# A graph layer's node stage with a feature-major copy of x, centring into PSUM, and row statistics split between VectorE and ScalarE

## The chip, the cores and the metric

One core of a Trainium2 chip. The metric is the device time of one execution in microseconds, the median of the runs.

## What is computed

There are 50,000 nodes with 512 features each (`x`, fp32), 12,500 edges (`src`, `dst`, sorted by `dst`) and a weight `w` of 512 rows by 1024 columns. In short:

```python
h = maximum(layernorm(x, axis=-1), 0)                 # eps 1e-5, no learned scale
mean = segment_sum(h[src], dst) / maximum(degree, 1)  # 0 for a node without edges
out = x + relu(concat([h, mean]) @ w.T)
```

## The kernel before

The work is cut into tiles of 128 rows. An **edge stage** of 98 tiles gathers `x[src]`, normalises, transposes, sums runs of equal `dst` by a scan, multiplies by one half of `w` and writes rows of a scratch array `edge_rows` to HBM. A **node stage** of 391 tiles (390 whole ones and one of 80 rows) normalises `x`, multiplies by the other half of `w`, adds the gathered edge row of each node that has one, applies ReLU and adds `x`. An fp32 product of good accuracy is made of three passes: each operand is split into a high part rounded to fp32r and a low remainder, and `product` (L1121) runs high by high, high by low and low by high over four chunks of 128 features, 12 matmuls of 512 columns for a tile. The splitting of the left operand costs one pass of ScalarE (high) and one of VectorE (low).

Nothing is planned at run time. Each engine has an order written out by hand, in `node_step(it, k)` of its block; tiles go in groups of U = 3, and a body of the loop covers 6 groups. What orders them are semaphores. A node tile `k` goes through these steps:

- SP (SyncE's queue) loads a group of three tiles of `x` into `xn`, six slots in a ring (`load_group`, L317), once the store that used the slot before has landed (L349).
- VectorE: `bn_stats` for each tile (L839), `bn_aggr` (L848); ScalarE: square root of the variance of a group (L582); VectorE: a Newton step on its reciprocal, six small operations that wait for one another (`chain_op`, L807 to L828), which end in scale and shift.
- ScalarE: `n_norm` (L593), `relu(scale * x + shift)` into `hn`; TensorE: `n_turn`, four transposes into `ps_t`, two banks (L1142); ScalarE: `n_high` (L610); VectorE: `n_low` (L1027).
- TensorE: the product into one of six banks `ps_y` (two own ones, and the edge stage's `ps_h` and `ps_a`; L1197).
- GpSimd (POOL): gathers the edge rows of the tile by an indirect DMA (L527), three tiles ahead.
- VectorE: `n_edge_part` (L1058), the gathered row times a 0/1 mask `has_edges`, plus the product, into `y`, three places; ScalarE: ReLU in place (L700); POOL: adds it to `x` in `xn` (L538); SP: stores a group (L358).

TensorE runs `n_turn(k+1)` and then the product of tile `k`, so the transposes of the next tile stand between two products. The last edge tiles already do the first steps of the first node tiles (lines with `e_left` or `left`). At the start, `w` is loaded row by row and transposed by TensorE (`turn_w`, L1097) through four banks, from which ScalarE and VectorE make `w_hi` and `w_lo`.

```python
                n_turn(it, k + 1)
                rows = n_rows(it, k)
                pe.wait_ge(n_lo, it * NB + k + 1)
                ...
                    pe.wait_ge(n_y, it * NB + (k - 6 + 1))
                product(ps_y[k % 6], h_hi[:, n_place(k), :, :], h_lo[:, n_place(k), :, :], 0, rows)
```

## Time and profile before

| | us |
|---|---|
| median of 3 runs (lowest, highest) | 1671.54 (1670.07, 1674.70) |
| the profiled execution, its span from first to last instruction | 1668.8 |
| TensorE busy | 1623.1 (97%) |
| VectorE busy | 1370.9 (82%) |
| GpSimd busy | 1156.7 (69%) |
| ScalarE busy | 957.0 (57%) |

The profiled execution has no time of its own beside the span; the median of the runs is 2.7 us above it, which is what lies around the first and the last instruction. The first 350 us are the edge stage, the rest is the node stage. Matmul busy time counts pipelined matmuls from start to end, so a busy TensorE is not one at its peak; distances from start to start say what an instruction really takes. Busy time of one engine is the union of its instructions, and neighbours on VectorE and ScalarE overlap a little.

### The profile page before, as it was taken

Reading aid. Unit: us, or ns where it says so; the run is one execution under the profiler, and the core shown is the slowest. Engines: PE = TensorE matmul, PEld = TensorE weight load, DVE = VectorE, ACT = ScalarE, POOL = GpSimd, SP = SyncE. Lnnn points to the kernel's source line nnn. Section 1 sums busy time; section 2 is a strip of 40 time slices with the busy share of each in tenths; the row PEclk is TensorE's granted clock in tenths of the full one; section 3 lists DMA queues with packets and bytes.
Section 4 is the critical chain, followed back from the end, with each engine's and each line's share of the span. In section 5 each row is a group of like instructions: output and inputs, shape, how many; then the busy total and the mean of one; then the engine's idle time right before and its main releaser. Section 6 shows DMA issues by size and latency. Waiting matters only on the chain.

```text
span 1668.8 us, 31409 instructions
## 1 busy us (share of the span) xinstructions
PE 1623.1 (97%) x7865; PEld 1292.1 (77%) x7865; DVE 1370.9 (82%) x3457; ACT 957.0 (57%) x1657; POOL 1156.7 (69%) x1221
## 2 busy tenths in 40 slices
PE   4999999999999999999999999999999999999997
PEld 3888888877777777777777777777777777777776
DVE  5999999978888878878877888777888887788785
ACT  2666666655555555555555555555555555555554
POOL 6677777537767777776777776777776777776775
PEclk8999999999999999999999999999999999999999
DMA  5677766835455554455555445455455555445442
GB/s 138 182 183 195 182 182 181 247 107 188 170 180 174 171 182 170 169 179 176 171 180 173 168 173 182 169 181 175 169 172 182 170 176 180 169 170 183 170 154 92
DMA packets 98031, 288.56 MB, mean 173 GB/s; under 512 B 32240, under 2 KB 32660, under 8 KB 98008
## 3 DMA queue, kind: packets, MB, share of 16 engines
q1 hardware_dynamic: 55576, 239.19, 40.7%
q0 software_dynamic: 42432, 49.12, 12.8%
q8 instruction: 9, 0.15, 0.0%
q14 instruction: 14, 0.11, 0.0%
HBM read 239.31 MB, written 128.39 MB: 220 GB/s over the span
## 4 chain that ended last, share of the span: by engine, by line
PE 40%; issue 19%; DVE 19%; ACT 10%; POOL 7%; DMA 1%; POOLq 1%; DVEq 1%; ACTq 0%; SPq 0%
PE ps_t L1142 9%; DVE n_small L818 7%; ACT hn L593 6%; DVE a_out L1058 4%; PE ps_a L1124 4%; PE ps_a L1125 4%; PE ps_a L1127 4%; PE ps_h L1127 4%; PE ps_h L1125 4%; PE ps_h L1124 4%; POOL slot_of_node L458 4%; ACT op_hi L610 4%; PE ps_y L1124 2%; POOL xe L454 2%; PE ps_y L1125 2%
## 5 line engine op out<-in xcount | busy, mean ns | idle before, releaser
L538 POOL TENSOR_TENSOR xn<-xn,a_out 128x512 f32<-128x512 f32 x391 | 502.9, 1286 | 310.4 <-ACT a_out L700 296.0
L610 ACT ACTIVATE op_hi<-ps_t 128x512 fp32r<-128x512 f32 x391 | 233.6, 597 | 438.9 <-PE ps_t L1142 437.4
L527 POOL DMA_INDIRECT xe<-edge_rows,node_idx x391 | 397.2, 1016 | 68.3 <-issue 39.0
L1124 PE MATMUL ps_a<-w_hi,op_hi 128*128 128x512 f32 x912 | 380.0, 417 | 2.1 <-DVE op_lo L942 2.1
L1125 PE MATMUL ps_a<-w_lo,op_hi 128*128 128x512 f32 x912 | 361.2, 396 | 0.0
L1027 DVE TENSOR_TENSOR op_lo<-ps_t,op_hi 128x512 fp32r<-128x512 f32 x391 | 268.9, 688 | 59.1 <-ACT op_hi L610 55.8
L593 ACT ACTIVATE hn<-xn,n_small 128x512 f32<-128x512 f32 x391 | 314.8, 805 | 1.3 <-DVE n_small L827 1.3
L700 ACT ACTIVATE a_out<-a_out 128x512 f32<-128x512 f32 x391 | 245.3, 627 | 116.1 <-DVE a_out L1058 115.5
L839 DVE BATCH_NORM_STATS2 n_bn<-xn 128x6 f32<-128x512 f32 x391 | 267.1, 684 | 0.0
L1142 PEld LDWEIGHTS ps_t<-ident,hn 128*128 128x128 f32 x1564 | 185.3, 141 | 105.3 <-ACT hn L593 56.1
L1142 PE MATMUL ps_t<-ident,hn 128*128 128x128 f32 x1564 | 241.6, 277 | 14.3 <-ACT hn L593 5.8
L1127 PE MATMUL ps_a<-w_hi,op_lo 128*128 128x512 f32 x912 | 250.5, 396 | 0.0
L1124 PE MATMUL ps_y<-w_hi,op_hi 128*128 128x512 f32 (+1 forms) x524 | 217.5, 415 | 0.0
L1124 PE MATMUL ps_h<-w_hi,op_hi 128*128 128x512 f32 x520 | 216.2, 416 | 0.0
L1125 PE MATMUL ps_y<-w_lo,op_hi 128*128 128x512 f32 (+1 forms) x524 | 207.1, 395 | 0.0
L1125 PE MATMUL ps_h<-w_lo,op_hi 128*128 128x512 f32 x520 | 205.4, 395 | 0.0
L1127 PEld LDWEIGHTS ps_a<-w_hi,op_lo 128*128 128x128 f32 x912 | 171.8, 188 | 42.2
L1124 PEld LDWEIGHTS ps_a<-w_hi,op_hi 128*128 128x128 f32 x912 | 172.2, 189 | 33.3 <-issue 2.5
L1125 PEld LDWEIGHTS ps_a<-w_lo,op_hi 128*128 128x128 f32 x912 | 172.8, 189 | 31.7
L1058 DVE SCALAR_TENSOR_TENSOR a_out<-xe,has_edges,ps_a 128x512 f32<-128x512 f32 x130 | 97.1, 747 | 93.2 <-PE ps_a L1127 67.4
L930 DVE TENSOR_TENSOR_SCAN agg<-goes_on,agg,ps_h 128x128 f32<-128x128 f32 x388 | 163.8, 464 | 1.6
L818 DVE SCALAR_TENSOR_TENSOR n_small<-n_mv,n_small 128x3 f32<-128x3 f32 x131 | 146.8, 1121 | 4.5
(102 smaller groups left out, 2087.1 us busy)
## 6 DMA issues: line engine op xcount, KB each, us to landing
xn<-x SPq DMA_DIRECT2D x130, 768.0 KB, 4.3
out<-xn SPq DMA_DIRECT2D x130, 768.0 KB, 3.3
edge_rows<-a_out SPq DMA_DIRECT2D x98, 256.0 KB, 3.7
xe<-edge_rows,node_idx POOLq DMA_INDIRECT x391, 3.9
d_all<-sorted_dst SPq DMA_DIRECT2D x16, 384.0 KB, 4.3
w_rows<-w SPq DMA_DIRECT2D x2, 1024.0 KB, 11.2
xe<-x,edge_idx POOLq DMA_INDIRECT x98, 4.8
slot_of_node<-edge_idx POOLq DMA_INDIRECT x98, 4.2
```

Source lines behind the costliest of these rows:

```text
L527: pool.indirect_dma_start(gathered[0:rows, r, :], None, a_dram, bass.IndirectOffsetOnAxis(node_idx[0:rows, (k // U) % 3, k % U:k % U + 1], 0),
L538: nc.gpsimd.tensor_tensor(place, place, y[0:rows, n_place(k), :], ALU.add).then_inc(n_added, 1)
L593: nc.scalar.activation(hn[0:rows, k % 3, :], xn[0:rows, g, k % U, :], ACT.Relu, bias=n_small[0:rows, g % 3, 5, k % U:k % U + 1], scale=n_s ...
L610: nc.scalar.activation(h_hi[:, n_place(k), :, 0:rows], ps_t[k % 2][:, :].rearrange("p (c n) -> p c n", c=FC)[:, :, 0:rows], ACT.Copy).then ...
L700: nc.scalar.activation(y[0:rows, n_place(k), :], y[0:rows, n_place(k), :], ACT.Relu).then_inc(n_relu, 1)
L818: nc.vector.scalar_tensor_tensor(out=vr, in0=var, scalar=EPS, in1=r0, op0=ALU.add, op1=ALU.mult).then_inc(count_sem, 1)
L839: nc.vector.bn_stats(n_bn[0:rows, g % 3, u, :], xn[0:rows, g, u, :]).then_inc(n_stats, 1)
L1027: nc.vector.tensor_tensor(h_lo[:, n_place(k), :, 0:rows], ps_t[k % 2][:, :].rearrange("p (c n) -> p c n", c=FC)[:, :, 0:rows], h_hi[:, n_p ...
L1124: nc.tensor.matmul(ps[0:rows, :], hi[:, c, 0:rows], w_hi[:, w0 + c, :], start=(c == 0), stop=False)
L1125: nc.tensor.matmul(ps[0:rows, :], hi[:, c, 0:rows], w_lo[:, w0 + c, :], start=False, stop=False)
L1127: last = nc.tensor.matmul(ps[0:rows, :], lo[:, c, 0:rows], w_hi[:, w0 + c, :], start=False, stop=(c == FC - 1))
L1142: last = nc.tensor.transpose(ps_t[k % 2][:, c * P:c * P + rows], hn[0:rows, k % 3, c * P:(c + 1) * P], ident[0:rows, 0:rows])
```

## The change

The host hands over two arrays in place of `w`: `wt`, which is `w` already in the order that TensorE wants, and `xt`, a second copy of `x` with features along partitions (0.79 MB for a group of 384 rows). The normalisation is reordered. With m and s the mean and the deviation of a row, relu((x - m) / s) is relu(x - m) / s, and 1/s is a positive number per row, which can be applied after the product. So:

- `n_norm`, `n_turn` and `turn_w` go. TensorE makes instead, once for a group, three transposes of a mean column broadcast over 128 columns, which leave the means of the group's rows on every partition (`n_mean_rows`, into `ps_m`).
- VectorE subtracts them from the feature-major copy, 1536 elements per partition in one instruction, into three banks of PSUM (`n_center`, `ps_c`). ScalarE's `n_high` and VectorE's `n_low` take the ReLU with them and work on 1536 elements, once for a group.
- ScalarE makes mean and variance of the third tile of each group by four instructions (`n_moments`); VectorE's `bn_stats` and `bn_aggr` handle the other two.
- The chain of small operations has one more reciprocal (s itself) and writes two of its values to PSUM; a further one multiplies the mask by s (`n_scale_step`). ScalarE's ReLU multiplies by 1/s.
- `ps_c` takes three banks and `ps_m` one, so `ps_y` has three in place of six. `xn` lies over `d_all`, an array of the edge stage. `x_turned` has three slots; `h_hi` and `h_lo` two of a group each.
- In each engine's order the steps stand at other places: see `node_step`. SP issues the load of `xt` behind that of `x`.

```diff
-        xn = sb("xn", [P, XR, U, F])
+        xn = d_all[:, 0:XR * U * F].bitcast(F32).rearrange("p (s u f) -> p s u f", s=XR, u=U)
+        x_turned = sb("x_turned", [P, 3, FC, GW])
+        h_hi = sb("h_hi", [P, 2, FC, GW], F32R)
+        h_lo = sb("h_lo", [P, 2, FC, GW], F32R)
...
-        hn = sb("hn", [P, 3, F])
+        n_turn = sb("n_turn", [P, F])
+        n_sum = sb("n_sum", [P, 2])
...
-        ps_t = [pb("ps_t0"), pb("ps_t1")]
-        ps_y = [pb("ps_y0"), pb("ps_y1"), *ps_h, *ps_a]
...
+        ps_c = ctx.enter_context(nc.psum_tensor("ps_c", [P, FC, GW], F32))
+        ps_m = pb("ps_m")
+        ps_y = [ps_h[0], ps_h[1], ps_a[0]]
+        n_root, n_std = ps_a[1][:, 0:U], ps_a[1][:, U:2 * U]
...
+            def load_turned(it, g):
...
+                sp.dma_start(x_turned[:, g % 3, :, 0:u * rows],
+                             xt[bass.ds(it * XR + g, 1), :, :, 0:u * rows].rearrange("a p c n -> p (a c) n")).then_inc(xt_loaded[g % 3], 16)
...
+                if g_inside(it, s + 3):
+                    sp.wait_ge(n_centered, it * XR + s + 1)
+                    load_turned(it, s + 3)
...
-                act.wait_ge(w_turned, n + 1)
-                nc.scalar.activation(w_hi[:, w_order[n], :], ps_w[n % 4][:, :], ACT.Copy).then_inc(w_hi_set, 1)
+                act.wait_ge(w_loaded[w_order[n] // FC], 16)
+                nc.scalar.activation(w_hi[:, w_order[n], :], w_rows[:, w_order[n], :], ACT.Copy).then_inc(w_hi_set, 1)
...
+            def n_moments(it, g):
+                if not g_inside(it, g) or isinstance(it, int) and it * XR + g == NG - 1:
...
+                place, mv = xn[:, g, U - 1, :], n_mv[:, g % 3, U - 1, :]
+                base = (it * XR + g) * 4
+                act.wait_ge(n_loaded[g], it * 16 + 16)
+                nc.scalar.activation(n_turn[:, :], place, ACT.Copy, scale=1.0 / F, accum_out=mv[:, 0:1]).then_inc(n_moment, 1)
+                act.wait_ge(n_moment, base + 1)
+                nc.scalar.activation(n_sum[:, 0:1], mv[:, 0:1], ACT.Copy, scale=-1.0).then_inc(n_moment, 1)
+                act.wait_ge(n_moment, base + 2)
+                nc.scalar.activation(n_turn[:, :], place, ACT.Square, bias=n_sum[:, 0:1],
+                                     accum_out=n_sum[:, 1:2]).then_inc(n_moment, 1)
+                act.wait_ge(n_moment, base + 3)
+                nc.scalar.activation(mv[:, 1:2], n_sum[:, 1:2], ACT.Copy, scale=1.0 / F).then_inc(n_moment, 1)
...
+                if rows == P:
+                    act.wait_ge(n_moment, (it * XR + g) * 4 + 4)
...
+            def n_high(it, g):
...
+                early = is_first(it) and g < 2
...
+                act.wait_ge(n_centered, it * XR + g + 1)
+                if not early:
+                    act.wait_ge(n_product, it * NB + (g - 1) * U)
+                nc.scalar.activation(h_hi[:, g % 2, :, 0:u * rows], ps_c[:, :, 0:u * rows], ACT.Relu).then_inc(n_hi, 1)
...
+                if left == 7:
+                    n_moments(0, 0)
+                elif left == 5:
                     n_sqrt(0, 0)
+                elif left == 4:
+                    n_moments(0, 1)
+                elif left == 3:
+                    n_high(0, 0)
                 elif left == 2:
-                    n_norm(0, 0)
-                elif left == 1:
-                    n_norm(0, 1)
-                    n_high(0, 0)
                     n_sqrt(0, 1)
             loop(act, TE, EB, edge_step, EB + 1)
                 rows = n_rows(it, k)
                 act.wait_ge(n_y, it * NB + k + 1)
-                nc.scalar.activation(y[0:rows, n_place(k), :], y[0:rows, n_place(k), :], ACT.Relu).then_inc(n_relu, 1)
+                nc.scalar.activation(y[0:rows, n_place(k), :], y[0:rows, n_place(k), :], ACT.Relu,
+                                     scale=n_small[0:rows, (k // U) % 3, 4, k % U:k % U + 1]).then_inc(n_relu, 1)
             def node_step(it, k):
-                norm_first = is_first(it) and k < U
-                n_high(it, k + 1)
-                if norm_first:
-                    n_norm(it, k + 2)
                 if not (is_first(it) and k == 0):
                     n_relu_step(it, k - 1)
-                if not norm_first:
-                    n_norm(it, k + 2)
+                if k % U == 0:
+                    n_high(it, k // U + 1)
+                if k % U == 1:
+                    n_moments(it, k // U + 2)
                 if k % U == U - 1:
                     n_sqrt(it, k // U + 2)
...
-                for v in range(U if rows == P else 1):
+                for v in range(U - 1 if rows == P else 1):
...
+            def n_root_step(it, g):
...
+                dve.wait_ge(n_sd, it * XR + g + 1)
+                nc.vector.reciprocal(n_root[0:rows, 0:u], n_small[0:rows, g % 3, 0, 0:u]).then_inc(n_chain, 1)
             def n_chain_step(it, g):
-                if isinstance(it, int) and it * NB + g * U >= NT:
...
                     return
                 it, g = later((it, g), XR, 0)
-                rows = n_rows(it, g * U)
-                u = U if rows == P else 1
-                dve.wait_ge(n_sd, (it * XR + g) + 1)
-                for n in range(CHAIN):
-                    chain_op(n, n_small[0:rows, g % 3, :, 0:u], n_mv[0:rows, g % 3, 0:u, :], n_chain,
-                             (it * XR + g) * CHAIN)
...
+                vr, q, c, r = (n_small[0:rows, g % 3, m, 0:u] for m in range(1, 5))
+                var, root, std = n_mv[0:rows, g % 3, 0:u, 1], n_root[0:rows, 0:u], n_std[0:rows, 0:u]
+                base = (it * XR + g) * CHAIN
+                dve.wait_ge(n_chain, base + 1)
+                nc.vector.scalar_tensor_tensor(out=vr, in0=var, scalar=EPS, in1=root, op0=ALU.add,
+                                               op1=ALU.mult).then_inc(n_chain, 1)
+                dve.wait_ge(n_chain, base + 2)
+                nc.vector.tensor_tensor(q, vr, root, ALU.mult).then_inc(n_chain, 1)
+                dve.wait_ge(n_chain, base + 3)
+                nc.vector.tensor_scalar(c, q, -0.5, 1.5, ALU.mult, ALU.add).then_inc(n_chain, 1)
+                dve.wait_ge(n_chain, base + 4)
+                nc.vector.tensor_tensor(r, c, root, ALU.mult).then_inc(n_chain, 1)
+                dve.wait_ge(n_chain, base + 5)
+                nc.vector.reciprocal(std, r).then_inc(n_chain, 1)
+            def n_scale_step(it, g):
...
+                dve.wait_ge(n_chain, (it * XR + g + 1) * CHAIN)
+                nc.vector.tensor_tensor(n_small[0:rows, g % 3, 5, 0:u], has_edges[0:rows, bass.ds((it * XR + g) * U, u)],
+                                        n_std[0:rows, 0:u], ALU.mult).then_inc(n_scale, 1)
+            def n_center(it, g):
...
+                dve.wait_ge(n_means, it * XR + g + 1)
+                dve.wait_ge(xt_loaded[g % 3], (it * 2 + g // 3) * 16 + 16)
+                means = ps_m[:, 0:u * rows].unsqueeze(1).to_broadcast([P, FC, u * rows])
+                nc.vector.tensor_tensor(ps_c[:, :, 0:u * rows], x_turned[:, g % 3, :, 0:u * rows], means,
+                                        ALU.subtract).then_inc(n_centered, 1)
+            def n_low(it, g):
...
+                dve.wait_ge(n_hi, it * XR + g + 1)
+                nc.vector.scalar_tensor_tensor(out=h_lo[:, g % 2, :, 0:u * rows], in0=ps_c[:, :, 0:u * rows], scalar=0.0,
+                                               in1=h_hi[:, g % 2, :, 0:u * rows].bitcast(F32), op0=ALU.max,
+                                               op1=ALU.subtract).then_inc(n_lo, 1)
...
-                if e_left(it, k) == 4:
-                    dve.wait_ge(n_stats, U)
-                    n_aggr_step(0, 0)
                 e_low(it, k + 2)
                 if is_first(it) and 1 <= k <= FC:
                     w_low(FC + k - 1)
                 left = e_left(it, k)
-                if left == 3:
-                    n_chain_step(0, 0)
-                if 0 < left <= EB + 1:
-                    n_stats_step(0, EB + 1 - left)
-                if left == 1:
-                    dve.wait_ge(n_stats, 2 * U)
+                if 3 <= left <= 2 * U + 2:
+                    n_stats_step(0, 2 * U + 2 - left)
+                if left == U + 3:
+                    dve.wait_ge(n_stats, 2)
+                    n_aggr_step(0, 0)
+                elif left == 4:
+                    n_center(0, 0)
+                elif left == 3:
+                    dve.wait_ge(n_stats, 4)
                     n_aggr_step(0, 1)
+                    n_low(0, 0)
...
                 dve.wait_ge(n_product, it * NB + k + 1)
+                dve.wait_ge(n_scale, it * XR + k // U + 1)
                 dve.wait_ge(n_gathered[k % 6], (it * 3 + k // 6) * 16 + 16)
...
-                                               scalar=has_edges[0:rows, bass.ds(it * NB + k, 1)],
-                                               in1=ps_y[k % 6][0:rows, :], op0=ALU.mult, op1=ALU.add).then_inc(n_y, 1)
+                                               scalar=n_small[0:rows, (k // U) % 3, 5, k % U:k % U + 1],
+                                               in1=ps_y[k % 3][0:rows, :], op0=ALU.mult, op1=ALU.add).then_inc(n_y, 1)
             dve.wait_ge(mask_set, 2)
             def node_step(it, k):
-                low_first = is_first(it) and k < U
-                if low_first:
-                    n_low(it, k + 1)
                 if not (is_first(it) and k == 0):
                     n_edge_part(it, k - 1)
+                if k % U == 0:
+                    n_center(it, k // U + 1)
+                if is_first(it) and k == 0:
+                    dve.wait_ge(e_out, TE)
+                    n_root_step(0, 0)
+                    n_chain_step(0, 0)
+                    n_scale_step(0, 0)
+                if k % U == 1:
+                    n_low(it, k // U + 1)
+                n_stats_step(it, k + 2 * U)
                 if k % U == U - 1:
+                    stats = it * (XR * 2) + (k // U + 3) * 2
+                    dve.wait_ge(n_stats, min(stats, 2 * NG - 1) if isinstance(it, int) else stats)
+                    n_root_step(it, k // U + 1)
                     n_aggr_step(it, k // U + 2)
-                if not low_first:
-                    n_low(it, k + 1)
-                if k % U == 0:
                     n_chain_step(it, k // U + 1)
-                n_stats_step(it, k + 2 * U + 1)
+                    n_scale_step(it, k // U + 1)
...
-            turn_w(0)
...
+            def n_mean_rows(it, g):
...
+                first = is_first(it) and g == 0
...
+                pe.wait_ge(n_aggr, it * XR + g + 1)
+                if rows == P:
+                    pe.wait_ge(n_moment, (it * XR + g) * 4 + 4)
+                if not first:
+                    pe.wait_ge(n_centered, it * XR + g)
+                for v in range(u):
+                    last = nc.tensor.transpose(ps_m[:, v * P:v * P + rows], n_mv[0:rows, g % 3, v, 0:1].to_broadcast([rows, P]),
                                                ident[0:rows, 0:rows])
-                last.then_inc(n_turned, 1)
+                last.then_inc(n_means, 1)
...
                 if e_left(it, k) == 1:
                     pe.wait_ge(w_lo_set, KW)
-                    n_turn(0, 0)
+                if e_left(it, k) == 4:
+                    n_mean_rows(0, 0)
...
-                n_turn(it, k + 1)
-                rows = n_rows(it, k)
-                pe.wait_ge(n_lo, it * NB + k + 1)
-                if is_first(it) and k == 4:
-                    pe.wait_ge(e_out, TE)
-                if not (is_first(it) and k < 6):
-                    pe.wait_ge(n_y, it * NB + (k - 6 + 1))
-                product(ps_y[k % 6], h_hi[:, n_place(k), :, :], h_lo[:, n_place(k), :, :], 0, rows).then_inc(n_product, 1)
+                if k % U == 0:
+                    n_mean_rows(it, k // U + 1)
+                rows, g, u = n_rows(it, k), k // U, k % U
+                pe.wait_ge(n_lo, it * XR + g + 1)
+                if is_first(it) and k == 2:
+                    pe.wait_ge(e_out, TE - 1)
+                if not (is_first(it) and k < 3):
+                    pe.wait_ge(n_y, it * NB + (k - 3 + 1))
+                product(ps_y[k % 3], h_hi[:, g % 2, :, u * P:(u + 1) * P], h_lo[:, g % 2, :, u * P:(u + 1) * P],
+                        0, rows).then_inc(n_product, 1)
```

## Rows read from the trace of the kernel before

**Rows 1.** Windows: stretch, length, busy us and count by engine, clock, DMA share, GB/s.
```profile
200.00:300.00 100.00, 100.00 (x497) 81.74 (x496) 99.03 (x341) 62.05 (x109) 72.12 (x94) 1.00 0.68 184
660.00:860.00 200.00, 198.10 (x960) 156.99 (x959) 160.06 (x360) 115.28 (x201) 141.80 (x141) 1.00 0.51 174
```

**Rows 2.** Timeline of TensorE in the node stage: start, duration, line.
```profile
906.66 0.48 PE L1124 MATMUL ps_h<-w_hi,op_hi 128*128 128x512 f32 x1
...
909.54 0.60 PE L1142 MATMUL ps_t<-ident,hn 128*128 128x128 f32 x4
909.90 0.48 PE L1124 MATMUL ps_a<-w_hi,op_hi 128*128 128x512 f32 x1
```

**Rows 3.** Timeline of TensorE at edge tile 96, eight matmuls apart.
```profile
346.17 0.39 PE L1124 MATMUL ps_a<-w_hi,op_hi 128*128 128x512 f32 x1
...
348.03 1.10 PE L1127 MATMUL ps_a<-w_hi,op_lo 128*128 128x512 f32 x4
```

**Rows 4.** Groups of instructions by line and shape: busy us, mean ns, idle before.
```profile
L538 POOL TENSOR_TENSOR xn<-xn,a_out 128x512 f32<-128x512 f32 x390 | 501.7, 1286 | 308.9 <-ACT a_out L700 294.5
L527 POOL DMA_INDIRECT xe<-edge_rows,node_idx x391 | 397.2, 1016 | 68.3 <-issue 39.0 <-ACT a_out L700 7.3 <-POOL node_idx L507 0.8
L593 ACT ACTIVATE hn<-xn,n_small 128x512 f32<-128x512 f32 x390 | 313.9, 805 | 1.3 <-DVE n_small L827 1.3
L1027 DVE TENSOR_TENSOR op_lo<-ps_t,op_hi 128x512 fp32r<-128x512 f32 x390 | 268.4, 688 | 59.1 <-ACT op_hi L610 55.8
L839 DVE BATCH_NORM_STATS2 n_bn<-xn 128x6 f32<-128x512 f32 x390 | 266.5, 684 | 0.0
L700 ACT ACTIVATE a_out<-a_out 128x512 f32<-128x512 f32 x390 | 244.7, 627 | 114.0 <-DVE a_out L1058 113.4
L610 ACT ACTIVATE op_hi<-ps_t 128x512 fp32r<-128x512 f32 x390 | 233.1, 598 | 438.0 <-PE ps_t L1142 436.6 <-issue 1.4
L1058 DVE SCALAR_TENSOR_TENSOR a_out<-xe,has_edges,ps_h 128x512 f32<-128x512 f32 x130 | 96.0, 739 | 63.1 <-PE ps_h L1127 63.1
L1027 DVE TENSOR_TENSOR op_lo<-ps_t,op_hi 128x320 fp32r<-128x320 f32 x1 | 0.5, 492 | 0.0
L610 ACT ACTIVATE op_hi<-ps_t 128x320 fp32r<-128x320 f32 x1 | 0.4, 438 | 0.9 <-PE ps_t L1142 0.9
```

**Rows 5.** Tile `n_small`: count, duration ns least/median/most, first and last start.
```profile
L818 DVE SCALAR_TENSOR_TENSOR n_small<-n_mv,n_small x131: 163/1165/1366, 348.8 to 1649.7; 128x3 f32<-128x3 f32 x130, 80x1 f32<-80x1 f32 x1
L823 DVE TENSOR_SCALAR n_small<-n_small x131: 150/169/1198, 349.2 to 1651.1; 128x3 f32<-128x3 f32 x130, 80x1 f32<-80x1 f32 x1
```

**Rows 6.** Timeline early in the node stage: VectorE's chain beside POOL's add.
```profile
376.67 0.17 DVE L816 RECIPROCAL n_small<-n_small 128x3 f32<-128x3 f32 x1
376.87 0.19 DVE L818 SCALAR_TENSOR_TENSOR n_small<-n_mv,n_small 128x3 f32<-128x3 f32 x1
...
377.18 1.29 POOL L538 TENSOR_TENSOR xn<-xn,a_out 128x512 f32<-128x512 f32 x1
377.29 1.20 DVE L823 TENSOR_SCALAR n_small<-n_small 128x3 f32<-128x3 f32 x1
```

**Rows 7.** DMA view from 660 to 860 us: queue, packets, MB, share of 16 engines; landing.
```profile
q1 hardware_dynamic: 5746, 31.37, 44.2%
q0 software_dynamic: 4800, 3.50, 6.8%
xn<-x SPq DMA_DIRECT2D x20, 768.0 KB, 4.2
```

**Rows 8.** The same view from 300 to 330 us.
```profile
xn<-x SPq DMA_DIRECT2D x5, 768.0 KB, 10.0
```

**Rows 9.** Timeline of the start, and of the passage from edge to node stage.
```profile
18.61 0.49 PE L1114 MATMUL ps_a<-ones,begin_row 1*98 1x1 f32 x2
...
350.79 0.63 PE L1142 MATMUL ps_t<-ident,hn 128*128 128x128 f32 x4 [1.67 <-ACT hn L593]
...
361.16 0.75 DVE L1058 SCALAR_TENSOR_TENSOR a_out<-xe,has_edges,ps_y 128x512 f32<-128x512 f32 x1 [1.90 <-DMA xe<-edge_rows,node_idx]
```

More of the change, by code:

```diff
@@ L31, with build @@
 EPS = 1e-5
-def build(nc, x, src, dst, w, out):
+def build(nc, x, xt, src, dst, wt, out):
     N, F = x.shape
     E = src.shape[0]
-    O = w.shape[0]
+    O = wt.shape[2]
     FC = F // P
```

134 lines of the change are left out of this document (60 added, 74 removed).

## The prediction

> **What bounds the kernel now.** I read the windows first, then the timeline of one group, then the groups of instructions. The windows say that the node stage is even: 200 us hold 60 tiles, so 3.33 us for a tile and 10.0 us for a group of three, and TensorE is busy for 99% of it [rows 1]. The edge stage in front has TensorE at 100% and VectorE at 99%; nothing of its steady part is touched. Is TensorE's 99% real work? In the timeline the tile from 906.66 to 909.90 takes 3.24 us from first matmul to first matmul, and the next transposes begin at 909.54, 0.36 us before the next product [rows 2]. At edge tile 96 no transposes stand in front of the product, and eight matmuls go by in 348.03 - 346.17 = 1.86 us, 0.2325 us each, 2.79 us for twelve [rows 3]. So the four transposes with the change of operand kind cost 3.24 - 2.79 = 0.45 us per tile. Three tiles at 3.24 make 9.72; the other 0.28 us of a group is a wait. VectorE is busy for 160.06 / 20 = 8.0 us of each 10.0, POOL for 7.1, ScalarE for 5.8 [rows 1]: TensorE is the bound, with VectorE near it.
>
> **The change, engine by engine, for one group of three node tiles.**
>
> *TensorE.* Removed: 12 transposes. Added: 3, of the broadcast mean. Four cost 0.36 plus 0.09 for the switch to the product; three cost 0.27 + 0.09 = 0.36, with 0.45 as the upper end. A group is 3 x 2.79 + 0.36 = **8.73 us** (to 8.82), against 9.72. The stationary operand with step zero is not in the trace; nothing there speaks for more than the 0.45 us.
>
> *VectorE.* Edge parts: 3 x 0.739 [rows 4] = 2.22, as before. `bn_stats`: 2 x 0.684 in place of 3. `n_low` and `n_center` are 1536 elements wide. The row of 320 elements took 0.492 and that of 512 took 0.688, thus 1.02 ns per element, and 0.688 + 1024 x 0.00102 = 1.73 us each [rows 4]. The upper end is three of the short ones, 2.06. `n_center` reads and writes PSUM in one instruction, which no row shows; I take 1.73, since `n_low`'s row already has a PSUM source and a PSUM target has no reason to halve the rate (the rival below prices it). Small operations: root, two `bn_aggr`, five of the chain and the scale, nine at 0.2 us from start to start [rows 6] = 1.8. One of them used to be dear: L818 has a median of 1.165 us and a least of 0.163 [rows 5]. Sum of durations: 2.22 + 1.37 + 3.46 + 1.8 = 8.85. The same addition for before (3 x 0.739 + 3 x 0.684 + 3 x 0.688 + 1.165 + 8 small ones at 0.2 = 9.1) stands against 8.0 of measured busy time, as neighbours overlap; with seven long ones in place of nine I take off 0.7, which leaves 8.15. One wait is new: `n_low` of a group needs `n_high`, which needs `n_center`. ScalarE's pass is 0.598 + 1024 x (0.598 - 0.438) / 192 = 1.45 us [rows 4], and behind the centring VectorE has only a `bn_stats` and an edge part, 0.684 + 0.739 less overlap, about 1.2. It waits some 0.3 us. **8.45 us**, 0.3 below TensorE; with the upper ends 9.1. If VectorE is busy at that point, an edge part is late next, and TensorE has a cover of three banks for it in place of six.
>
> *ScalarE.* `n_norm` (3 x 0.805 [rows 4]) goes. The ReLU gets a scale per row: half of the 0.178 us between L593 (scale and shift) and L700 (neither), so 3 x 0.72; `n_high` 1.45; `n_moments` two passes between 0.63 and 0.81 and two small ones of 0.2 to 0.3; what writing the sums costs is not in the trace, from nothing to as much as two more small ones. I take 2.3 for all, and 0.3 for the root: 6.2 of 8.7 us. The ReLU of the next tile is queued behind these four waits on their own results; POOL's add and later the place `y` wait for that. Their slack is one tile.
>
> *POOL.* Unchanged: 3 adds of 1.286 and 3 gathers of 1.016 [rows 4], 7.1 us busy with the copy of indices [rows 1], and near 8.0 with the gaps of some 0.15 us around each of its six long instructions. It fits under 8.7 by little.
>
> *SP and DMA.* SP issues one load more per group, behind the load of `x` and a wait for a centring done two groups before; the store behind it isn't due then. From 660 to 860 us the two queues took 44.2% and 6.8% of the engines' time [rows 7]. The first moved 31.37 MB, so 88.4 us for 31.37 MB or 355 GB/s when on. A further 0.79 MB per group costs 2.2 us; now it is 5.1 of 10.0, then 7.3 of 8.9, 82%. The landing of 4.2 us [rows 7] may go to the 10.0 seen under load [rows 8]. `xt` is asked for when the group three before it, less one, has been stored, which leaves some 11 us. Cost nothing; if that cover goes, the centring is late and the whole group with it.
>
> **Once, not per group.** The start: the small matmul at 18.61 [rows 9] stands in TensorE's order behind the first transposes of `w`, which wait for `w`; it is free of them after, -2.5 us (0 to -6). The passage: 1.67 us of TensorE waiting for `hn` before 350.79 goes. Against it, the first gathered row is used at 361.16 [rows 9], some 7 us after the last edge product (350.79 + 0.36 + 2.79 = 353.9), and `aggr` of group 2 stands behind that on VectorE, while TensorE needs it for the means after three tiles, 8.7 us on: with the chain and `n_low` between, +3 us (0 to 5). The three `xt` loads fall into the edge stage's last 15 us, where `x` already took 10.0 us to land [rows 8]: +2 (0 to 6). Together +1.
>
> **The sum.** TensorE's 8.73 with 0.17 us of waits, somewhat less than the 0.28 of before but not none, since VectorE and POOL are both within 8% of it: 8.9. There are 130 groups: 130 x (10.0 - 8.9) = 143 us. The span is 1668.8 us and would be 1526.8; the median stands 2.7 above the span, so **about 1530 us**.
>
> **A rule that speaks against it.** In the row at 377.29 a `tensor_scalar` with one source took 1.20 us, and POOL's add ran from 377.18 to 378.47; at its median it takes 0.169 [rows 5, 6]. L818, with two SBUF sources, meets the add in nearly every group. The Trainium skill (SBUF — State Buffer, Who interferes with whom) says that an instruction in a two-port mode or with two SBUF inputs shares a lock with GpSimd, and whoever comes second waits for the other's whole instruction. By that rule, the trace agrees: putting root and deviation into PSUM frees the chain of its two-source meetings, but `c`, a `tensor_scalar` from SBUF to SBUF, stays exposed.
>
> **Rivals.**
> - *The lock moves to `c`.* If the add is running when `c` comes, VectorE loses up to 1.1 us per group: 8.45 + 1.1 = 9.55, and VectorE becomes the bound. 1671.5 - 130 x 0.45 = 1613. Against: counted from the edge part before the chain, `c` begins at 0.65 + 4 x 0.2 = 1.4 us and the add at 0.74 + 0.72 + two handovers of 0.1 = 1.65. For: 0.25 us is little, and POOL may be late. With it I count any mixture that ends at 9.15 to 9.6. Chance 0.20.
> - *Transfers.* If the engines reach only 256 GB/s or so with three large streams in place of two, a group's 2.54 MB last 9.9 us: about 1660. Against: 355 GB/s when on. With milder forms from 9.6 up: 0.05.
> - *Slower: wide instructions through PSUM at half rate.* If centring and low take twice 1.73 us, VectorE needs 8.45 + 3.46 = 11.9 us: 1671.5 + 130 x 1.9 = 1919. It decides from 5.0 us for the two together, where VectorE passes 10.0. For: no row has both PSUM read and write, or three banks. Against: L1027 and L1058 read PSUM at 1.02 ns per element. Chance 0.05.
> - *It doesn't do what it says:* TensorE's time isn't freed as the means wait for ScalarE's moments each group. They'd have to be 2.5 us late: 0.02, no change.
>
> **How the numbers follow.** Forecast (8.7 to 9.15 us per group) 0.68; the lock or a mixture 0.20; transfers 0.05; slower 0.05; no change 0.02. The floor is 8.73 with the start's full gain: 1671.5 - 165 - 4 = 1502. The forecast's upper end, 9.15 and +5 of once-only costs, is 1566; to leave out no more than 0.2 the range reaches into the lock's case, to 9.35, 1590. What the measurement can tell from no change is about 0.3%, 5 us. Faster 0.92, the same 0.02, slower 0.06.
>
> **What would show it.** Right: products from first matmul to first matmul 2.79 us apart within a group and some 3.15 over its end; centring and low near 1.73; the small ones of the chain at 0.17 to 0.2; VectorE at 94% or more; DMA at 0.8. Wrong: a mean of `c` above 0.5 us with an add beside it (first rival); centring idle for `xt` (second); centring above 2.5 (third); gaps before the mean transposes that wait for `n_mv` (fourth).

## The result and the profile after

The median of 4 runs is 1609.99 us (1608.06 to 1614.38), beside 1670.91 us for the kernel before on the same chip: ratio 0.9639, 95% interval [0.9624, 0.9654]. The kernel is 61 us faster; the forecast was 1530 us, and the range ended at 1590. The profiled execution has a span of 1607.4 us.

Windows of the kernel after over 200 us of the node stage, and the DMA view of the same stretch (columns as in [rows 1, 7]; the last number of a transfer is its landing, the median time from issue to arrival in us):

```profile
700.00:900.00 200.00, 185.88 (x813) 144.91 (x811) 164.59 (x332) 115.56 (x230) 148.58 (x147) 1.00 0.81 264
```
```profile
q1 hardware_dynamic: 8995, 49.08, 74.5%
...
d_all<-x SPq DMA_DIRECT2D x21, 768.0 KB, 4.6
x_turned<-xt SPq DMA_DIRECT2D x21, 768.0 KB, 7.0
out<-d_all SPq DMA_DIRECT2D x21, 768.0 KB, 8.2
xe<-edge_rows,node_idx POOLq DMA_INDIRECT x63, 7.7
```

No engine is full: TensorE is busy for 93% of the stretch, where it was for 99% before. For the period of a group I take the centrings between 450 and 1450 us (count, least/median/most in ns, first and last start):

```profile
L924 DVE TENSOR_TENSOR ps_c<-x_turned,ps_m x105: 1757/1764/1764, 451.3 to 1448.1; 128x1536 f32<-128x1536 f32 x105
```

996.8 us for 104 periods, **9.58 us per group**, where 8.9 were forecast; before it is 10.03, by the same view of L818 (992.7 us for 99). With 21 groups in the 200 us, VectorE is busy for 164.59 / 21 = 7.84 us of each, POOL for 7.08, ScalarE for 5.50. So something that isn't an engine sets the period. The groups of instructions by line and shape, in the same stretch, name it (busy us, mean ns, idle before):

```profile
L924 DVE TENSOR_TENSOR ps_c<-x_turned,ps_m 128x1536 f32<-128x1536 f32 x21 | 37.0, 1763 | 18.4 <-DMA x_turned<-xt 18.2
L935 DVE SCALAR_TENSOR_TENSOR h_lo<-ps_c,h_hi 128x1536 fp32r<-128x1536 f32 x21 | 36.9, 1758 | 6.5 <-ACT h_hi L631 6.5
L631 ACT ACTIVATE h_hi<-ps_c 128x1536 fp32r<-128x1536 f32 x21 | 30.6, 1456 | 40.8 <-DVE ps_c L924 40.8
L1195 PE MATMUL ps_m<-ident,n_mv 128*128 128x128 f32 x60 | 10.3, 280 | 13.1 <-DVE n_mv L868 13.1
L596 ACT ACTIVATION_READ_ACCUMULATOR n_turn<-d_all 128x1 f32 x21 | 4.0, 190 | 0.0
L897 DVE TENSOR_SCALAR n_small<-n_small 128x3 f32<-128x3 f32 x20 | 3.4, 169 | 0.7
```

The durations are as forecast: centring and low 1.76 each (1.73), high 1.46 (1.45). `c`, the chain's `tensor_scalar` (L897), takes 0.169 and never more than 0.172 in 131 groups, so the lock of the first rival did not strike. But the centring waited 18.2 us for `xt`, 0.9 us per group. Over the whole kernel it is 102.2 us, in 111 of 131 groups. The forecast had 0.17 us of TensorE's waits per group, 22 us, and the result lies 80 us above it: a wait of some 102 us has the right size. What it really costs takes an experiment, since a wait of one engine need not be lost time. The timelines of SP's queue and of VectorE show where the wait comes from:

```profile
799.16 0.35 SPq L323 DMA_DIRECT2D d_all<-x  x1
799.70 0.34 SPq L331 DMA_DIRECT2D x_turned<-xt  x1
800.29 0.36 SPq L372 DMA_DIRECT2D out<-d_all  x1
809.08 0.35 SPq L323 DMA_DIRECT2D d_all<-x  x1
809.62 0.34 SPq L331 DMA_DIRECT2D x_turned<-xt  x1
810.15 0.36 SPq L372 DMA_DIRECT2D out<-d_all  x1
```
```profile
804.05 0.17 DVE L897 TENSOR_SCALAR n_small<-n_small 128x3 f32<-128x3 f32 x1
...
805.07 0.75 DVE L1115 SCALAR_TENSOR_TENSOR a_out<-xe,n_small,ps_a 128x512 f32<-128x512 f32 x1
807.20 1.76 DVE L924 TENSOR_TENSOR ps_c<-x_turned,ps_m 128x1536 f32<-128x1536 f32 x1 [1.39 <-DMA x_turned<-xt]
```

SP issues `x`, `xt` and the store within 1.1 us, then nothing for 8.8 us. Its waits over the whole kernel (us in total, times, longest):

```profile
SPq L323 <- DMA out<-d_all: 915.8, 121, 8.7
...
SPq L372 <- POOL d_all L552: 46.4, 13, 15.3
```

The same view of the kernel before, and the landing of its store:

```profile
SPq L358 <- POOL xn L538: 764.1, 126, 14.9
SPq L324 <- DMA out<-xn: 360.8, 124, 4.5
```
```profile
out<-xn SPq DMA_DIRECT2D x20, 768.0 KB, 3.3
```

The load of `x` stands behind a wait for the landing of the previous store. That store was issued behind two loads of 0.79 MB and lands 8.2 us later, where it took 3.3 us before. When it has landed, the next three go out together. This loop has a period by itself. From 450 to 1450 us the next load of `x` is issued 8.43 us behind the store in the mean (7.9 to 9.3), and the next store 1.16 us behind that load: 9.59 us, and a group takes 9.58. SP waited for POOL's add for no more than 1.3 us in all of that stretch. Before, SP waited for stores for 360.8 us over the whole kernel, and for POOL's add for 764.1: the store came when the work was done. Now the work is done when the transfers allow it. `xt`, issued at 799.70, was wanted at about 805.8 (the centring at 807.20 less its wait of 1.39), a lead of 6.1 us against a landing of 7.5 here and 7.0 in the median.

My theory was then: the order of SP's queue, not the amount of data, costs the 80 us. Rivals: the DMA engines are too slow for three streams, and the wait for `xt` only hides another bound just below 9.58.

### The profile page after: what moved, and what is told of

It reads as the page before. It is cut to its first block, busy times and chain, and to the rows that moved or that the text cites. A ratio compares the mean times of both kernels' runs of the same rounds, so it can differ in the third digit from the quotient of the medians.

```text
span 1607.4 us, 29436 instructions
## 1 busy us (share of the span) xinstructions
PE 1488.4 (93%) x6660; PEld 1171.4 (73%) x6660; DVE 1350.6 (84%) x3199; ACT 923.6 (57%) x1786; POOL 1157.4 (72%) x1221
## 4 chain that ended last, share of the span: by engine, by line
POOL 32%; issue 32%; PE 19%; DMA 11%; DVE 2%; POOLq 2%; ACT 1%; SPq 1%; DVEq 0%; ACTq 0%
POOL xe L541 19%; POOL d_all L552 11%; DMA out<-d_all 8%; PE ps_a L1174 5%; PE ps_a L1175 5%; PE ps_a L1177 5%; PE ps_h L1210 2%; POOL node_idx L521 1%; DMA edge_rows<-a_out 1%; DVE agg L1006 1%; POOLq L541 1%; DVE ps_c L924 1%; POOLq L550 1%; DMA slot_of_node<-edge_idx 0%; DMA x_turned<-xt 0%
## 5 line engine op out<-in xcount | busy, mean ns | idle before, releaser
L552 POOL TENSOR_TENSOR d_all<-d_all,a_out 128x512 f32<-128x512 f32 x391 | 504.8, 1291 | 245.4 <-ACT a_out L721 232.5
L721 ACT ACTIVATE a_out<-a_out,n_small 128x512 f32<-128x512 f32 x391 | 281.3, 719 | 275.7 <-DVE a_out L1115 275.7
L1174 PE MATMUL ps_h<-w_hi,h_hi 128*128 128x512 f32 x1044 | 424.5, 407 | 0.0
L1175 PE MATMUL ps_h<-w_lo,h_hi 128*128 128x512 f32 x1044 | 413.1, 396 | 0.0
L924 DVE TENSOR_TENSOR ps_c<-x_turned,ps_m 128x1536 f32<-128x1536 f32 x131 | 229.6, 1752 | 104.6 <-DMA x_turned<-xt 102.2
L1177 PE MATMUL ps_h<-w_hi,h_lo 128*128 128x512 f32 x1044 | 286.4, 396 | 0.0
L935 DVE SCALAR_TENSOR_TENSOR h_lo<-ps_c,h_hi 128x1536 fp32r<-128x1536 f32 x131 | 229.0, 1748 | 37.4 <-ACT h_hi L631 37.1
L1174 PE MATMUL ps_a<-w_hi,h_hi 128*128 128x512 f32 x520 | 205.5, 395 | 0.0
L1174 PE MATMUL ps_a<-w_hi,op_hi 128*128 128x512 f32 x392 | 163.8, 418 | 6.7 <-DVE op_lo L1018 2.9
L1175 PE MATMUL ps_a<-w_lo,op_hi 128*128 128x512 f32 x392 | 155.8, 397 | 0.0
```

The costliest lines, as they stand in the source:

```text
L552: nc.gpsimd.tensor_tensor(place, place, y[0:rows, n_place(k), :], ALU.add).then_inc(n_added, 1)
L721: nc.scalar.activation(y[0:rows, n_place(k), :], y[0:rows, n_place(k), :], ACT.Relu, scale=n_small[0:rows, (k // U) % 3, 4, k % U:k % U + ...
L924: nc.vector.tensor_tensor(ps_c[:, :, 0:u * rows], x_turned[:, g % 3, :, 0:u * rows], means, ALU.subtract).then_inc(n_centered, 1)
L935: nc.vector.scalar_tensor_tensor(out=h_lo[:, g % 2, :, 0:u * rows], in0=ps_c[:, :, 0:u * rows], scalar=0.0, in1=h_hi[:, g % 2, :, 0:u * ro ...
L1174: nc.tensor.matmul(ps[0:rows, :], hi[:, c, 0:rows], w_hi[:, w0 + c, :], start=(c == 0), stop=False)
L1175: nc.tensor.matmul(ps[0:rows, :], hi[:, c, 0:rows], w_lo[:, w0 + c, :], start=False, stop=False)
```

## The experiments

Each ratio is to the kernel before, run on the same chip; where two kernels ran on different chips, differences of their medians carry 2 or 3 us of the chips. The kernel of the first experiment is called the first kernel; all but the second and third experiment start from it.

**`xt` ahead of the wait.** In the kernel after, SP issues `xt` before it waits for the store, so that `xt` no longer hangs on a store.

```diff
+                if g_inside(it, s + 3):
+                    sp.wait_ge(n_centered, it * XR + s + 1)
+                    load_turned(it, s + 3)
                 if not (is_first(it) and s == 0):
                     pit, pk = later((it, s), XR, -1)
                     sp.wait_ge(n_stored[pk], 16 * (pit + 1))
                 load_group(b, ks)
-                if g_inside(it, s + 3):
-                    sp.wait_ge(n_centered, it * XR + s + 1)
-                    load_turned(it, s + 3)
```

> The load of xt is issued before SyncE waits for the store of the group before, not after it; nothing else moves. In the changed kernel VectorE waits 0.9 us per group for that load, which was issued some 6 us ahead of its use, and the store takes 8.2 us to land since it stands behind two loads of 0.79 MB. Order theory (the wait is one of place in SyncE's queue): the wait goes, a group falls from 9.5 to about 8.9 us, TensorE's 8.73 being the floor, and the time is 1610 - 130 x 0.6 = 1532 us, 1520 to 1550. Transfer theory (three streams of 0.79 MB in 9.5 us are what the engines carry in such bursts): the wait moves to another load or store, and the time stays at 1595 to 1620.

Measured: **1509.62 us** (1508.23 to 1510.84), ratio 0.9042 [0.9027, 0.9058], 10 us below the range that was expected, as a group takes 8.73 us and not 8.9. Windows and DMA view of this kernel, same stretch:

```profile
700.00:900.00 200.00, 200.00 (x896) 161.25 (x895) 179.33 (x364) 128.23 (x253) 163.74 (x162) 1.00 0.81 292
```
```profile
d_all<-x SPq DMA_DIRECT2D x23, 768.0 KB, 4.5
out<-d_all SPq DMA_DIRECT2D x23, 768.0 KB, 3.7
```

The same view of the centrings gives

```profile
L923 DVE TENSOR_TENSOR ps_c<-x_turned,ps_m x115: 1754/1755/1758, 448.7 to 1443.5; 128x1536 f32<-128x1536 f32 x115
```

which is 994.8 us for 114 periods, 8.73 us each. TensorE is at 100%, the centring waits for no transfer, and more bytes per second move than in the kernel after (292 against 264 GB/s) at the same share of time. The store lands in 3.7 us again: no load is issued right ahead of it (`xt` follows it by 0.6 us, and `x` comes after its landing). The timeline of TensorE shows a group (first matmuls of products and the mean transposes between two of them):

```profile
800.02 0.40 PE L1173 MATMUL ps_h<-w_hi,h_hi 128*128 128x512 f32 x1
...
802.82 0.40 PE L1173 MATMUL ps_a<-w_hi,h_hi 128*128 128x512 f32 x1
...
805.62 0.49 PE L1194 MATMUL ps_m<-ident,n_mv 128*128 128x128 f32 x3
805.87 0.47 PE L1173 MATMUL ps_h<-w_hi,h_hi 128*128 128x512 f32 x1
...
808.74 0.40 PE L1173 MATMUL ps_h<-w_hi,h_hi 128*128 128x512 f32 x1
```

From the first matmul of one product to that of the next it is 2.80 us where nothing stands between them, 3.05 across the mean transposes and 2.87 behind them. The whole group goes from 800.02 to 808.74, 8.72 us.

**No `xt` at all.** In the kernel after, the loads of `xt` after the first three groups are left out with the wait for them, so later groups are centred on old data; the rest of the work stays.

```diff
-                if g_inside(it, s + 3):
-                    sp.wait_ge(n_centered, it * XR + s + 1)
-                    load_turned(it, s + 3)
...
-                dve.wait_ge(xt_loaded[g % 3], (it * 2 + g // 3) * 16 + 16)
+                if early:
+                    dve.wait_ge(xt_loaded[g % 3], 16)
```

> Leaves the load of xt out after the first three groups: the centring takes what lies in the three slots. It takes away the transfer with its place in the queue. Both theories expect a group of about 8.9 us and 1525 to 1545 us, with the store landing in 3.3 us again. If it stays at 1600, neither the transfer nor its place is what holds the group, but VectorE's own chain of work. Compared with e1_xt_first it says what the transfer costs apart from its place: order theory nothing (under 10 us between them), transfer theory all of the 70 us.

Measured: 1507.41 us (1507.01 to 1509.07), ratio 0.9026 [0.9011, 0.9041]. The DMA share falls from 0.81 to 0.59. Against the first kernel this is 2.2 us, 0.15%, and the intervals overlap. So the bytes of `xt` cost nothing that can be told once they are asked for in time. The rival of slow transfers falls.

**`x` loaded earlier.** In the kernel after, `x` is loaded four groups ahead in place of five, so that its load waits for the store of two groups before. The order of the queue stays.

```diff
-                b, ks = later((it, s), XR, XR - 1)
-                if not (is_first(it) and s == 0):
-                    pit, pk = later((it, s), XR, -1)
+                b, ks = later((it, s), XR, XR - 2)
+                if not (is_first(it) and s < 2):
+                    pit, pk = later((it, s), XR, -2)
```

> x is loaded four groups ahead in place of five, so that SyncE waits before it for the store of two groups before, which has long landed; the load of xt keeps its place behind that of x. Order theory with the gate at the store's landing: both loads are issued right behind the store, some 8 us earlier; the wait on xt goes as in e1_xt_first, 1520 to 1550 us. Rival (xt must stand ahead of the load of x, since the two together take over 6 us to land): a part of the wait stays, 1560 to 1600 us. Transfer theory: 1595 to 1620.

Measured: 1510.07 us (1509.96 to 1513.19), ratio 0.9043 [0.9027, 0.9058]. Landings from 700 to 900 us:

```profile
out<-d_all SPq DMA_DIRECT2D x23, 768.0 KB, 3.9
d_all<-x SPq DMA_DIRECT2D x23, 768.0 KB, 6.0
x_turned<-xt SPq DMA_DIRECT2D x23, 768.0 KB, 7.8
```

The store is now issued ahead of both loads, and they land later for it. `xt` lands later than in the kernel after and costs nothing, since it is issued early enough. It is the second way out of the same loop, with the same result. The loop (loads wait for a store that stands behind loads) is the cause; the place of `xt` in it is how it reached VectorE.

**The chain's values in SBUF.** The first kernel with root and deviation in SBUF in place of PSUM, which asks what the move to PSUM is worth.

```diff
-        n_root, n_std = ps_a[1][:, 0:U], ps_a[1][:, U:2 * U]
+        n_root, n_std = sb("n_root", [P, U]), sb("n_std", [P, U])
```

> e1_xt_first with the root's reciprocal and the deviation in SBUF in place of PSUM, so that three operations of VectorE's chain have two SBUF sources again. In the changed kernel the add of GpSimd starts about 0.9 us after the root's reciprocal, that is between the fifth and sixth small operation; the last one, the mask times the deviation, starts inside the add. Lock theory: that one (or the one before) takes 0.9 to 1.2 us in place of 0.16, VectorE's 8.45 us per group become 9.4 and more, and the time is 60 to 90 us above that of e1_xt_first. Rival (the meeting is off the path, since VectorE has slack): within 15 us of e1_xt_first.

Measured: 1552.49 us (1551.40 to 1554.49), ratio 0.9295 [0.9279, 0.9310], 43 us slower than the first kernel: more than the rival allows, less than the 60 to 90 expected. Timeline of VectorE's chain and of POOL's add:

```profile
798.65 0.17 DVE L896 TENSOR_SCALAR n_small<-n_small 128x3 f32<-128x3 f32 x1
798.85 0.17 DVE L898 TENSOR_TENSOR n_small<-n_small,n_root 128x3 f32<-128x3 f32 x1
799.05 0.17 DVE L900 RECIPROCAL n_std<-n_small 128x3 f32<-128x3 f32 x1
799.37 0.92 DVE L910 TENSOR_TENSOR n_small<-has_edges,n_std 128x3 f32<-128x3 f32 x1
```
```profile
798.97 1.29 POOL L551 TENSOR_TENSOR d_all<-d_all,a_out 128x512 f32<-128x512 f32 x1 [0.74 <-ACT a_out L720]
```

The add runs from 798.97 to 800.26. The reciprocal at 799.05, one source, takes its usual 0.17 us beside it. The product of mask and deviation at 799.37, two SBUF sources, ends at 800.29, with the add; free it takes 0.158. A median of 0.916 us for it adds 0.76 us per group, or 99 us. Only 43 arrived, because VectorE had some idle time to give: the first kernel's period was TensorE's 8.73 us, with 0.9 us of VectorE idle in it (0.24 of them waits for TensorE), and here it is 9.07 us, with 0.6 us idle. VectorE is busy for 94% of the time in place of 90%. The Trainium skill (SBUF — State Buffer, Who interferes with whom) has the rule of the shared lock for two SBUF inputs; the trace agrees, with this 0.92 us.

**All row statistics on VectorE.** The first kernel without `n_moments`: `bn_stats` and `bn_aggr` for all three tiles on VectorE.

```diff
-                if not n_inside(it, k) or k % U == U - 1:
+                if not n_inside(it, k):
...
-                for v in range(U - 1 if rows == P else 1):
+                for v in range(U if rows == P else 1):
```

> e1_xt_first with the statistics of the third tile of each group back on VectorE, so this part of the change is undone alone. In e1_xt_first VectorE is busy for 7.8 us of a group's 8.70 and waits little: its own path, with the overlaps, is about 8.4 us. One more bn_stats (0.60 us from start to start) and bn_aggr (0.09) make it 9.1, which is above TensorE's 8.70. Theory (VectorE becomes the bound): 1510 + 130 x 0.4 = 1562 us, 1540 to 1575. Rival (its idle time of 0.9 us per group takes it in, so the part was worth nothing): 1505 to 1520.

Measured: **1675.59 us** (1673.82 to 1678.32), ratio 1.0023 [1.0013, 1.0033]. It costs 166 us against the first kernel (164 by the ratios, as the two ran on different chips), far above both expectations: I had priced work and not position. By work it is 0.60 us for a `bn_stats` and less than 0.1 for the aggregate, on a VectorE that in the first kernel waited some 0.5 us per group, 0.24 of them for TensorE. The period is 10.03 us. The timeline shows what came on top (VectorE, then POOL's add):

```profile
802.29 0.68 DVE L854 BATCH_NORM_STATS2 n_bn<-d_all 128x6 f32<-128x512 f32 x1
803.01 0.18 DVE L874 RECIPROCAL ps_a<-n_small 128x3 f32<-128x3 f32 x1
...
803.65 0.85 DVE L892 TENSOR_SCALAR n_small<-n_small 128x3 f32<-128x3 f32 x1
804.54 0.16 DVE L894 TENSOR_TENSOR n_small<-n_small,ps_a 128x3 f32<-128x3 f32 x1
```
```profile
803.21 1.27 POOL L551 TENSOR_TENSOR d_all<-d_all,a_out 128x512 f32<-128x512 f32 x1 [0.73 <-ACT a_out L716]
```

The third `bn_stats` stands right ahead of the chain and pushes it into the add. `c`, 0.169 us when free, now ends with the add at 804.50. This is my first rival, in a kernel where it could act. In the kernel after, `c` begins at 804.05 and the add at 804.38, so it escapes by 0.33 us. That a position in time was the cause needed its own test.

**The same with `q` in PSUM.** The kernel of the experiment above with one value moved, so that `c` reads PSUM:

```diff
-                vr, q, c, r = (n_small[0:rows, g % 3, m, 0:u] for m in range(1, 5))
+                vr, _, c, r = (n_small[0:rows, g % 3, m, 0:u] for m in range(1, 5))
+                q = ps_a[1][0:rows, 2 * U:2 * U + u]
```

> The kernel of e5_stats_vector (all row statistics on VectorE, 1675.6 us, 10.05 us per group) with one value of the chain of small operations moved: `q` goes to PSUM, so the `tensor_scalar` that makes `c` reads PSUM in place of SBUF. Theory (the lock with GpSimd's add takes the group's time: `c` took 0.85 us in the mean where it takes 0.17 free, and the chain stands on the path to the centring): `c` falls to 0.15 to 0.2 us, the group to 10.05 - 0.7 = 9.35 us, the time to 1675.6 - 130 x 0.7 = about 1585 us (1570 to 1605). Rival (the third `bn_stats` and the late `bn_aggr` are the whole price, and `c` is only where an otherwise present wait shows): 1665 to 1677 us, with the time of `c` reappearing as a wait elsewhere on VectorE.

Measured: **1590.00 us** (1588.16 to 1590.70), ratio 0.9505 [0.9490, 0.9519]. In this kernel POOL's add runs over most of the chain, `c` included, and `c` isn't held:

```profile
699.55 1.26 POOL L551 TENSOR_TENSOR d_all<-d_all,a_out 128x512 f32<-128x512 f32 x1 [0.74 <-ACT a_out L716]
...
699.99 0.16 DVE L893 TENSOR_SCALAR n_small<-ps_a 128x3 f32<-128x3 f32 x1
700.19 0.16 DVE L895 TENSOR_TENSOR n_small<-n_small,ps_a 128x3 f32<-128x3 f32 x1
```

So of the 166 us, 86 were the lock and 80 were VectorE's additional work: the period is now 9.34 us, and VectorE waits for nothing in it but the handovers between its own steps and ScalarE's high part (0.3 us).

**The same move in the best version** (below), which asks whether the lock still takes something there.

> The kernel of e7_first_group (1504.5 us) with the same one move of `q` to PSUM. Theory (with two of three row statistics on VectorE the chain runs before GpSimd's add, so the lock costs nothing and its removal brings nothing): 1503 to 1506 us. Rival (a part of the groups meets the add even here, and some of the 0.3 to 0.4 us per group that VectorE waits for TensorE hides it): 1495 to 1502 us.

Measured: 1505.58 us (1503.83 to 1506.56), ratio 0.9002 [0.8990, 0.9015]. It brings nothing. In that kernel `c` ends before the add begins (704.91 against 705.07 in one group), and what follows it in the chain has an operand in PSUM.

**The passage, part one.** The first kernel with the first three loads of `xt` issued behind the edge tiles 3 to 5 in place of the last ones.

```diff
                 sp.wait_ge(e_out, it * EB + k + 1)
+                if is_first(it) and k >= 3:
+                    load_turned(0, k - 3)
...
-                    if it * EB + k - EAHEAD < 3:
-                        load_turned(0, it * EB + k - EAHEAD)
```

> e1_xt_first with the first three loads of xt moved from the last edge tiles to edge tiles 3 to 5. In e1_xt_first ScalarE waits 3.1 us there for stores of edge rows, and TensorE 2.0 us behind it; before the change TensorE had no such wait. Theory (the three loads fill the engines while x is loaded): these waits go, 2 to 4 us less than e1_xt_first, 1505 to 1508. Rival (the five loads of x alone fill them): no difference, within 1 us.

Measured: 1508.15 us (1507.49 to 1509.92), ratio 0.9024 [0.9012, 0.9037]. In the first kernel TensorE waits 0.46 and 1.50 us behind ScalarE, which waits for stores of `edge_rows`. Both waits are gone here. From the edge transposes that stand ahead of these waits (328.54, here 330.03) to the first node product (355.67, here 355.20) it is 27.1 us in the first kernel and 25.2 here, so the 2 us are gained at that place. They don't show as such in the whole time: the same transposes come 1.5 us later here (by scatter or by the early loads, which the runs can't tell apart), the medians differ by 1.5, and the intervals of the two ratios overlap.

**The passage, part two.** On top of that, in the first node group VectorE does `n_low` and the chain of group 1 and the statistics of group 2 before the three edge parts, and ScalarE makes the moments of group 2 one tile earlier.

```diff
-                if k % U == 1:
+                if k % U == 1 and not (is_first(it) and k == 1) or is_first(it) and k == 0:
                     n_moments(it, k // U + 2)
...
+                if is_first(it) and k == 0:
+                    n_low(0, 1)
+                    n_stats_step(0, 2 * U)
+                    n_stats_step(0, 2 * U + 1)
+                    dve.wait_ge(n_stats, 6)
+                    n_root_step(0, 1)
+                    n_aggr_step(0, 2)
+                    n_chain_step(0, 1)
+                    n_scale_step(0, 1)
+                if is_first(it) and k < U:
+                    return
```

> e6_xt_early with the work of the first group put into another order: VectorE makes the low part of group 1, the statistics of group 2 and the chain of group 1 before it waits for the first gathered row, and ScalarE the moments of group 2 before its first ReLU. In e1_xt_first TensorE waits 3.4 us for the statistics of group 2 before the fourth product. Theory (they are late only since they stand behind the first edge part): this wait falls to under 1.5 us, that is to what the three banks leave of the wait for the first gathered row, and the time is 2 to 4 us under e6_xt_early, 1502 to 1506. Rival (the wait for the gathered row takes its place in full): within 1 us of e6_xt_early.

Measured: **1504.47 us** (1503.80 to 1504.90), ratio 0.9000 [0.8987, 0.9012], the best version. Timeline of TensorE at the means of group 2, first in the kernel of part one, then here:

```profile
367.55 0.73 PE L1194 MATMUL ps_m<-ident,n_mv 128*128 128x128 f32 x3 [3.71 <-DVE n_mv L867]
```
```profile
364.22 0.49 PE L1205 MATMUL ps_m<-ident,n_mv 128*128 128x128 f32 x3
365.04 0.47 PE L1184 MATMUL ps_h<-w_hi,h_hi 128*128 128x512 f32 x1 [0.32 <-DVE a_out L1114]
```

The wait of 3.71 us goes and 0.32 us takes its place; 3.7 us arrive in the median. Which of the two moves, VectorE's or ScalarE's, is needed for it was not tried apart.

## Why the prediction was wrong, and where it was right

**The step that failed** is in the paragraph on SP and DMA: "`xt` is asked for when the group three before it, less one, has been stored, which leaves some 11 us. Cost nothing". The sentence behind it ("if that cover goes, the centring is late and the whole group with it") is what happened. The landing of the load was allowed for (up to 10.0 us; it took 7.0). The cover was not there: the 11 us were counted for a store that lands as fast as before, and the paragraph says of the store behind `xt` that it "isn't due then", while it goes out 0.6 us behind `xt`. I had charged the new load's 2.2 us to the engines' share, and that was right (82% forecast, 81% measured). I had not charged it to the latency of the store behind it in the same queue, nor asked who waits for that store: the next loads, by SP's own wait. Landing 3.3 us became 8.2, the loop closed at 9.58 us, and the lead was 6.1 us. It costs 100 us: 1610.0 against 1509.6 with two steps of SP's order swapped. The rival on transfers has the sign that showed (a centring idle for `xt`) and a rate near the measured one, 256 against 264 GB/s. It is excluded all the same, since 292 GB/s flowed when the order was right. The number nearest to the result is the first rival's, 1613 us, and that is chance: its mechanism, a held `c`, did not occur.

**Wrong beside it, and small.** The forecast kept 0.17 us of waits per group out of caution: with `xt` in time there are none (8.73 is the price of TensorE's work). So of the failed step's 100 us, 80 stand against the forecast. VectorE was put at 8.45 us with its wait; busy it is 7.8, of which I had forecast 8.15. ScalarE was put at 6.2 and is busy for 5.5, though the moments are as priced, 0.62 + 0.19 + 0.20 + 0.72 + 0.19 + 0.20 = 2.1 us against 2.3.

**Right, term by term.** TensorE's group: 8.73 forecast, 8.73 measured; products 2.80 us apart against 2.79, 3.05 over the group's end against some 3.15, and 2.87 once more behind it. Centring, low and high within 2%, so PSUM as source and target at once costs no rate, and the slower rival falls. ReLU 0.719 against 0.72. The chain at 0.15 to 0.18 us each, in place of L818's 1.165 [rows 5]. The lock's margin, from the start of `c` to that of the add, was forecast as 0.25 us and is 0.33. With the failed step put right the kernel takes 1509.6 us, inside the range of 1503 to 1590.

**Once only.** Forecast +1 us together. It is best read from the first kernel, whose groups all have one period: 1668.8 - 130 x (10.03 - 8.73) = 1499.8 against a span of 1506.4, so **+7**. Distances on TensorE between the same points, before and in the first kernel, name nearly all of it:

- The start: the edge transposes that stand at 329.99 before stand at 328.54, 1.5 us earlier, where 2.5 were forecast. In two other kernels with the same start they stand at 329.15 (the kernel after) and 330.25 (the fourth experiment), so no gain can be told from the scatter.
- From there to the first node product: 24.4 us before and 27.1 in the first kernel, +2.7. ScalarE waits for stores of `edge_rows` beside the new loads (I had +2). The wait for `hn` is gone, but the 1.7 us forecast for it did not come whole: a wait of 1.39 us, for which the profile shows no cause, stands before the last edge product in its place.
- From there to the fourth node product: 12.3 us in place of a group's 8.7, +3.6, as the means of group 2 come late (I had +3, by the mechanism named).
- The fourth product takes 4.4 us to the next one in place of 2.9, +1.5, at a lower clock, which I had not priced.

That makes +6. The wait for the means and the slow matmuls behind it, in the kernel after:

```profile
369.67 0.90 PE L1195 MATMUL ps_m<-ident,n_mv 128*128 128x128 f32 x3 [4.25 <-DVE n_mv L868]
370.22 0.78 PE L1174 MATMUL ps_h<-w_hi,h_hi 128*128 128x512 f32 x1
370.80 0.63 PE L1175 MATMUL ps_h<-w_lo,h_hi 128*128 128x512 f32 x1
```

**What the parts of the change are worth**, the first two measured with `xt` in time: the ScalarE share of the statistics 166 us (80 as work, 86 because it keeps the chain ahead of POOL's add), the chain's values in PSUM 43 us, the order of the loads, which the change had wrong, 100 us.

## What to carry to other kernels

When a change puts one more transfer into a queue, charge it to the share of the engines and also to the landing time of everything behind it in that queue, and then ask who waits for those landings. If it is the queue itself, the loop has a period of its own, and a load that nobody needs to delay belongs ahead of the wait. The price of an instruction that can meet another engine's lock depends on its place in time: work moved in front of a chain can cost more than its own duration, and a PSUM operand takes the chain out of it.

## What the runs showed of the hardware

- Landing times followed the place in the queue while the rate had room. With `x`, `xt` and store issued in this order within 1.1 us they landed after 4.6, 7.0 and 8.2 us. With store, `x` and `xt` in this order (third experiment) they landed after 3.9, 6.0 and 7.8. Gathers of the other queue took 7.7 us to land beside `xt` and 3.9 without it (second experiment), and no engine waited for them in the steady part.
- An activation that also sums its row (`accum_out`) is followed by a separate instruction of 0.19 us that reads the accumulator.
- After the wait of 4.25 us the matmuls from 370.80 to 373.78 stand 0.42 us apart, and from 375.03 on 0.23 again. The granted clock was 0.94 from 350 to 370 us and 0.93 from 370 to 400, so for a part of this it was the lower of its two levels, 1.2 GHz in place of 2.4. In the best version, with a wait of 0.32 us in its place, it is 1.00 in both stretches. In the first kernel, after a wait of 3.38 us, the lower clock cost 1.5 us on top of the wait.
- A `tensor_scalar` of three elements per partition, SBUF to SBUF, was held until GpSimd's add ended (median 0.85 us in the fifth experiment), and with its source in PSUM it was not (0.16 us inside the add). A reciprocal, SBUF to SBUF, was never held: in the fourth experiment that of the deviation starts inside an add in 116 of 124 groups from 376 to 1500 us, and takes 0.177 us at most.
